# Embedding, first layer norm and token quantisation of a two-layer tower put into one stage that works by batch

**Profile.** The page is one execution under the profiler, slowest core; times in us unless marked ns, Lnnn a source line. Parts: engine busy times, 40 slices in busy tenths (PEclk is TensorE's granted clock), DMA queues, the critical chain, the costliest instruction groups (busy, mean ns, idle before and its releaser), DMA issues. The chain is left out here.

```text
span 1749.9 us, 27751 instructions
## 1 busy us (share of the span) xinstructions
PE 1168.3 (67%) x7405; PEld 656.6 (38%) x7448; DVE 1311.5 (75%) x2244; ACT 707.1 (40%) x1721; POOL 588.0 (34%) x984
## 2 busy tenths in 40 slices
PE   0004665467777599994688898659996999603860
PEld 0003444222222133332355555335554677503750
DVE  4698999788888699996989989369876686432532
ACT  0004222489999500001266667635443444101220
POOL 5342222443232100003256667645431222243016
PEclk9998768555555555556999999969998999756985
DMA  3436000111111111112222221050000000025965
GB/s 69 51 61 72 27 28 24 40 34 33 36 30 36 34 42 48 42 42 91 52 63 62 64 62 45 26 187 6 1 1 2 1 1 1 0 87 173 300 223 178
DMA packets 98386, 103.88 MB, mean 59 GB/s; under 512 B 13144, under 2 KB 94296, under 8 KB 98304
## 3 DMA queue, kind: packets, MB, share of 16 engines
q1 hardware_dynamic: 76240, 73.38, 15.4%
q0 software_dynamic: 4656, 12.72, 3.4%
q10 hardware_dynamic: 17408, 16.78, 2.9%
HBM read 68.10 MB, written 34.73 MB: 59 GB/s over the span
## 5 line engine op out<-in xcount | busy, mean ns | idle before, releaser
L887 DVE TENSOR_REDUCE neg_max<-PS 128x256 f32 (+3 forms) x512 | 385.9, 820 | 36.9 <-PE PS L808 34.8
L1333 DVE TENSOR_REDUCE m_q_max<-PS 128x4 f32<-128x512 f32 (+2 forms) x192 | 194.6, 1043 | 27.9 <-PE PS L1059 23.3
L920 ACT ACTIVATE PS<-PS,neg_max 128x384 f32<-128x384 f32 (+2 forms) x384 | 213.0, 560 | 3.2 <-DVE neg_max L887 0.6
L1304 ACT ACTIVATE m_probs<-PS 128x512 int8<-128x512 f32 (+1 forms) x352 | 175.2, 569 | 80.2 <-PE PS L1059 80.1
L1194 POOL CAST m_steps<-m_probs 128x2048 bf16<-128x2048 int8 (+3 forms) x128 | 165.7, 1322 | 116.7 <-ACT m_probs L1304 113.8
L804 PE MATMUL PS<-sa_qk 32*128 32x384 bf16 (+3 forms) x512 | 114.3, 443 | 71.5 <-ACT PS L920 62.9
L1052 PE MATMUL PS<-mq_other,mq_own 128*128 128x256 bf16 (+3 forms) x505 | 103.5, 308 | 51.0 <-DVE m_q_max L1333 39.6
L804 PE MATMUL PS<-sb_qk 32*128 32x256 bf16 (+3 forms) x512 | 114.2, 443 | 8.7 <-DMA sb_qk<-KT 6.2
L932 POOL TENSOR_TENSOR sa_narrow<-sa_narrow 128x256 f32<-128x256 f32 (+2 forms) x192 | 69.2, 361 | 149.6 <-ACT sa_narrow L914 120.2
L1052 PE MATMUL PS<-mk_other,mk_own 128*128 128x256 bf16 (+3 forms) x485 | 108.4, 298 | 10.7 <-ACT m_probs L1304 5.1
L808 PE MATMUL PS<-mask_k,ident 128*128 128x128 bf16 x512 | 101.2, 301 | 0.0
(11 more groups left out here) (433 smaller groups left out, 2649.5 us busy)
## 6 DMA issues: line engine op xcount, KB each, us to landing
e_w<-in_L_ffn_weights SPq DMA_DIRECT2D x64, 192.0 KB, 4.0
YS<-f_zero SPq DMA_DIRECT2D x16, 512.0 KB, 6.6
e_y<-YS ACTq DMA_DIRECT2D x32, 256.0 KB, 4.8
RS<-e_res ACTq DMA_DIRECT2D x32, 256.0 KB, 4.3
sa_qk<-QT SPq DMA_DIRECT2D x32, 128.0 KB, 2.1
sa_qk<-KT SPq DMA_DIRECT2D x32, 128.0 KB, 2.1
sb_qk<-QT SPq DMA_DIRECT2D x32, 128.0 KB, 2.1
sb_qk<-KT SPq DMA_DIRECT2D x32, 128.0 KB, 2.1
```

The costliest lines, as they stand in the source:

```text
L887: nc.vector.tensor_reduce(out[:, t, bass.ds(b * HG + hg, 1), h:h + 2].rearrange("p g h -> p (g h)"), g.PS[:, 2 * (u % SETS):2 * (u % SETS) ...
L920: last = nc.scalar.activation(bank, bank, ACT.Exp, bias=at(out), accum_out=at(sums))
L1304: nc.scalar.activation(key_tile(probs, h, t)[:, heads[0]:heads[-1] + 1], g.PS[:, WEIGHED + at % 3, 0:len(heads) * w].rearrange("p (n c) -> ...
L1333: v.tensor_reduce(out=q_max[:, half, t, hg * HG + heads[0]:hg * HG + heads[-1] + 1], in_=banks.rearrange("p b (n c) -> p b n c", c=w) if p ...
```

**Starting point.**

| | us |
|---|---|
| median of 3 runs | 1749.79 (1749.28 to 1751.68) |
| the profiled execution's own time | 1751.81 |
| its span | 1749.9 |
| VectorE busy | 1311.5 (75%) |
| TensorE matmuls busy | 1168.3 (67%) |
| ScalarE busy | 707.1 (40%) |
| GpSimd busy | 588.0 (34%) |

**Task.**

```python
def _dmd_dequant(x):
    half = float(1 << BITS - 1)                # BITS = 8
    s1 = _max_scale_rp(x, -2)                  # power of two above the largest of each column
    x = x / s1[..., None, :]
    s2 = _max_scale_rp(x, -1)                  # and then of each row
    x = x / s2[..., None]
    q = jnp.clip(jnp.round(x * half), -half, half - 1.0)
    return s1[..., None, :] * q * (s2 / half)[..., None]

def qmatmul(x, y):
    return jnp.matmul(_dmd_dequant(x), _dmd_dequant(y))

# _L0_attn_ref
qkv = qmatmul(hidden_states.reshape(-1, E), w_attn) + b_attn
...
out = qmatmul(out.reshape(-1, E), w_proj) + b_proj

# reference(x, ...), x is 8 x 512 tokens, E = 256
h = _L0_tok_ref(x, L0_tok_weights)             # positions from the tokens, one table row each
h = h + _L0_attn_ref(_layernorm(h, axis=-1), L0_attn_w_attn, L0_attn_b_attn, L0_attn_w_proj, L0_attn_b_proj)
h = h + _L0_ffn_ref(_layernorm(h, axis=-1), L0_ffn_w_gate, L0_ffn_w_up, L0_ffn_w_down)
h = h + _L1_attn_ref(_layernorm(h, axis=-1), L1_attn_Wq, L1_attn_bq, ...)
h = h + _L1_ffn_ref(_layernorm(h, axis=-1), L1_ffn_router_w, L1_ffn_router_b, ...)
```

**Change tried.** The first three stages become one, `embed_and_quantise`.

- Weights: TensorE turns both matrices into PSUM, VectorE takes the column maxima there along the free dimension, and TensorE spreads the scales and their inverses to all partitions by products with a column of the identity. No `partition_all_reduce` is left in the kernel.
- Gathers: GpSimd issues those of batches 0 to 5, makes the pad rows and the norm's scales of these batches, issues the gathers of batches 6 and 7, makes the small copies that the weight fold needs, and then the scales of batches 6 and 7 and the bias rows.
- Norm: the reciprocal deviation is worked out on GpSimd by `first_scales`, which the kernel has for its later norms, in place of the root on ScalarE and the chain on VectorE. ScalarE normalises all tiles, with scale and offset as operands.
- Quantisation of tokens: column maxima are taken batch by batch on VectorE, turned and spread by TensorE. The tiles are then worked in four rounds of two batches: multiply by the inverse column scale (read from PSUM), row maxima, lift on ScalarE, clip and round on VectorE.
- The column scale of the tokens is multiplied into the rows of the quantised weights WA, no longer into the quantised tokens.

The core of the diff, with whole removed functions left out (they stand above):

```diff
@@ -63,67 +63,132 @@
...
-def constants_and_tokens(nc, g, tokens, table, wa, wp, w_attn, w_proj):
+def embed_and_quantise(nc, g, a, X, XQ, xs, pads):
...
+        EARLY, PAIR = 6, 2
+        matrices = ((0, 3 * E), (3 * E, 4 * E))
 
         @block.sync
         def _(sp):
-            sp.dma_start(tok[:], tokens).then_inc(tokens_in, 16)
-            sp.dma_start(wa[:], w_attn.rearrange("(c p) n -> p c n", p=P)).then_inc(w_in, 16)
-            sp.dma_start(wp[:], w_proj.rearrange("(c p) n -> p c n", p=P)).then_inc(w_in, 16)
-            sp.wait_ge(w_in, 32)
+            sp.dma_start(tok[:], a["x"]).then_inc(tokens_in, 16)
+            for n, name in enumerate(("L0_attn_w_attn", "L0_attn_w_proj")):
+                lo, hi = matrices[n]
+                sp.dma_start(W[:, :, lo:hi], a[name].rearrange("(c p) n -> p c n", p=P)).then_inc(w_in, 16)
+
+        norm_chain = Chain(nc.gpsimd, ln_chain)
+
+        def scales(pool, lo, hi):
+            pool.wait_ge(counted, hi * TB)
+            first_scales(nc, pool, norm_chain, g, lo, 1, hi - lo, ln)
+            part = slice(lo * TB, hi * TB)
+            norm_chain.go(nc.gpsimd.tensor_tensor(offset[:, part], g.mean[:, part], g.rstd[:, part], ALU.mult))
+            norm_chain.wait()
+            nc.gpsimd.tensor_single_scalar(offset[:, part], offset[:, part], -1.0, ALU.mult).then_inc(scaled, 1)
 
...
         @block.gpsimd
         def _(pool):
             st = Steps(pool, made)
...
+            def gather(batches):
+                for t in range(batches[0] * TB, batches[-1] * TB + TB):
+                    nc.gpsimd.indirect_dma_start(out=g.H[:, t, :], out_offset=None, in_=a["L0_tok_weights"],
+                                                 in_offset=bass.IndirectOffsetOnAxis(ap=rows[:, t:t + 1], axis=0)
+                                                 ).then_inc(gathered[t // TB], 16)
+
             pool.wait_ge(rows_ready, 1)
+            gather(range(EARLY))
+            st = Steps(pool, padded)
+            for n, first in enumerate((3, 0)):
+                st.link(nc.gpsimd.memset(pads[:, n], 1.0))
+                st.link(nc.gpsimd.affine_select(out=pads[:, n], in_=pads[:, n], compare_op=ALU.is_ge, fill=0.0,
+                                                base=-first, pattern=[[0, S]], channel_multiplier=1))
+                st.link(nc.gpsimd.affine_select(out=pads[:, n], in_=pads[:, n], compare_op=ALU.is_ge, fill=0.0,
+                                                base=first + 2, pattern=[[0, S]], channel_multiplier=-1))
+            scales(pool, 0, EARLY)
+            gather(range(EARLY, B))
+
+        @block.tensor
+        def _(pe):
+            pe.wait_ge(made, 5)
+            pe.wait_ge(pos_ready, 1)
+            for t in range(TB):
+                last = nc.tensor.transpose(g.PS[:, 0, t * B:(t + 1) * B], pos[:, t * P:(t + 1) * P], g.identf[0:B, 0:B])
+            last.then_inc(pos_turned, 1)
+            pe.wait_ge(w_in, 32)
+            for j in range(NW):
+                for e in range(EC):
+                    last = nc.tensor.transpose(g.PS[:, 1 + j // 2, j % 2 * E + e * P:j % 2 * E + (e + 1) * P],
+                                               W[:, e, j * P:(j + 1) * P], g.identf[:])
...
+            pe.wait_ge(wc_ready, 1)
+            nc.tensor.transpose(g.PS[0:2 * NW, 5, 0:P], wc[:].rearrange("p k j -> p (k j)"), g.identf[:]).then_inc(wc_turned, 1)
+            pe.wait_ge(wc_copied, 1)
+            for k in range(2):
+                for j in range(NW):
+                    n = k * NW + j
+                    last = nc.tensor.matmul(g.PS[:, 1 + n // 4, n % 4 * P:(n % 4 + 1) * P],
+                                            g.identf[0:2 * NW, n:n + 1].broadcast_to([2 * NW, P]), w_rows[:],
+                                            start=True, stop=True, skip_group_check=True)
+            last.then_inc(w_spread, 1)
+            pe.wait_ge(w_done, 2)
+
...
+        w_row = lambda k, lo, hi: g.PS[:, 1 + 2 * k:3 + 2 * k, :].rearrange("p b n -> p (b n)")[:, lo:hi]
+
+        @block.scalar
+        def _(act):
+            act.wait_ge(wc_turned, 1)
+            nc.scalar.activation(w_rows[:], g.PS[0:2 * NW, 5, 0:P], ACT.Copy).then_inc(wc_copied, 1)
+            act.wait_ge(w_lift_ready, 1)
+            for n, (lo, hi) in enumerate(matrices):
+                for e in range(EC):
+                    nc.scalar.activation(W[:, e, lo:hi], W[:, e, lo:hi], ACT.Copy, scale=w_inv[:, n, e:e + 1], bias=ROUND
+                                         ).then_inc(w_lifted, 1)
+
+        def counts(dve, b):
+            dve.wait_ge(gathered[b], 16 * TB)
+            for t in range(b * TB, b * TB + TB):
+                nc.vector.bn_stats(g.stats[:, t, :], g.H[:, t, :]).then_inc(counted, 1)
 
...
@@ -140,103 +205,118 @@
             dve.wait_ge(pos_turned, 1)
             nc.vector.tensor_copy(rows[:].rearrange("p (b t) -> p t b", b=B),
                                   g.PS[:, 0, 0:T].rearrange("p (t b) -> p t b", b=B)).then_inc(rows_ready, 1)
+
+            st = Steps(dve, w_chain)
+            for n in range(2):
+                dve.wait_ge(w_turned, n + 1)
+                st.link(nc.vector.tensor_reduce(w_col[:, 4 * n:4 * n + 4], g.PS[:, 1 + 2 * n:3 + 2 * n, :].rearrange(
+                    "p b (j n) -> p (b j) n", n=E), AX, ALU.max, apply_absolute_value=True))
+            pow2_up(nc, st, wc[:, 0], wc[:, 1], w_col[:], EPS_Q, w_tmp[:])
+            dve.sem_inc(wc_ready, 1)
+            counts(dve, 0)
+            dve.wait_ge(w_spread, 1)
+            st.link(nc.vector.tensor_tensor(W[:], W[:], w_row(1, 0, 4 * E).unsqueeze(1).broadcast_to([P, EC, 4 * E]), ALU.mult))
+            for n, (lo, hi) in enumerate(matrices):
+                st.link(nc.vector.tensor_reduce(w_max[:, n], W[:, :, lo:hi], AX, ALU.max, apply_absolute_value=True))
+            pow2_up(nc, st, w_scale[:], w_inv[:], w_max[:], EPS_Q, w_part[:])
+            st.link(nc.vector.tensor_single_scalar(w_inv[:], w_inv[:], 128.0, ALU.mult))
+            dve.sem_inc(w_lift_ready, 1)
+            st.link(nc.vector.tensor_single_scalar(w_scale[:], w_scale[:], 1.0 / 128, ALU.mult))
+            counts(dve, 1)
+            counts(dve, 2)
+            dve.wait_ge(w_lifted, 2 * EC)
+            st.link(nc.vector.tensor_scalar(W[:], W[:], ROUND + 127.0, ROUND, ALU.min, ALU.subtract))
+            for n, out in enumerate((g.WA, g.WP)):
+                lo, hi = matrices[n]
+                for e in range(EC):
+                    last = nc.vector.scalar_tensor_tensor(out=out[:, e], in0=W[:, e, lo:hi], scalar=w_scale[:, n, e:e + 1],
+                                                          in1=w_row(0, lo, hi), op0=ALU.mult, op1=ALU.mult)
+                last.then_inc(w_done, 1)
+            for b in range(3, EARLY):
+                counts(dve, b)
+
+        fold_weights(nc, g, [a["L1_attn_" + n] for n in ("Wq", "Wk", "Wv", "Wo")],
+                     [a["L1_attn_" + n] for n in ("bq", "bk", "bv", "bo")], block, c)
+
+        @block.gpsimd
+        def _(pool):
+            scales(pool, EARLY, B)
+
+        bias_rows(nc, g, a["L0_attn_b_attn"], block, c)
+
+        @block.sync
+        def _(sp):
+            sp.wait_ge(padded, 6)
+            for n, dst in enumerate((g.QT, g.KT)):
+                sp.dma_start(dst.rearrange("g (h r) c -> r (g h) c", r=STRIP)[HD:STRIP],
+                             pads[:, n].unsqueeze(1).broadcast_to([HD, NG * HG, S])).then_inc(g.pads_in, 16)
 
         @block.tensor
         def _(pe):
+            pe.wait_ge(col_ready, 1)
+            for e in range(EC):
+                last = nc.tensor.transpose(g.PS[:, 0, e * P:(e + 1) * P], col[:, e * P:(e + 1) * P], g.identf[:])
+            last.then_inc(col_turned, 1)
+            pe.wait_ge(inv_ready, 1)
+            nc.tensor.transpose(g.PS[0:EC, 1, 0:P], x_inv[:], g.identf[:]).then_inc(inv_turned, 1)
+            pe.wait_ge(inv_copied, 1)
+            for e in range(EC):
+                last = nc.tensor.matmul(g.PS[:, 2, e * P:(e + 1) * P], g.identf[0:EC, e:e + 1].broadcast_to([EC, P]), x_row[:],
+                                        start=True, stop=True, skip_group_check=True)
+            last.then_inc(inv_spread, 1)
+
...
+        @block.scalar
+        def _(act):
+            for b in range(B):
+                act.wait_ge(scaled, 1 if b < EARLY else 2)
+                for t in range(b * TB, b * TB + TB):
+                    nc.scalar.activation(X[:, t], g.H[:, t], ACT.Identity, scale=g.rstd[:, t:t + 1], bias=offset[:, t:t + 1]
+                                         ).then_inc(normed, 1)
+            act.wait_ge(inv_turned, 1)
+            nc.scalar.activation(x_row[:], g.PS[0:EC, 1, 0:P], ACT.Copy).then_inc(inv_copied, 1)
+            for b in range(B):
+                act.wait_ge(lift_ready, b // PAIR + 1)
+                for t in range(b * TB, b * TB + TB):
+                    nc.scalar.activation(X[:, t], X[:, t], ACT.Copy, scale=x_s2i[:, t:t + 1], bias=ROUND).then_inc(lifted, 1)
 
         @block.vector
```

(109 more changed lines are left out.)

119 lines of the change are left out of this document (1 added, 118 removed).

**Forecast.** The stage before the first token diagonal (155.9 us), mostly VectorE in series, was taken as the bound; the new order ends it at 128, a gain of 28 us, less 2 for sharing: 1724 us, between 1712 and 1738.

**Outcome.** Change in run time: -0.89%.

The changed kernel takes 1739.63 us (median of 7 runs, 1732.0 to 1743.8), the kernel before, run beside it, 1755.55 us (7 runs, 1749.28 to 1760.23). The ratio is 0.9911, 95% interval 0.9890 to 0.9932: 15.9 us or 0.9% faster. The forecast was 1724 us, 26 us faster, with a range that ended at 1738.

A forecast was written before the change was run, and what follows sets the result against it.

The forecast's parts named there:

- when the norm can start: ScalarE's normalising, behind the weight fold whose last step needs GpSimd after the late gathers (end 65 us): starts near 67 us.
- the 128 of the sum: End of the stage from tokens to quantised rows: 128 us in place of 155.9, a gain of 28 us before sharing.
- the landing of the late rows: Last eight gathers end at 65 us; VectorE's statistics of the last batches end at 79, with no wait for rows.
- The first norm scales: GpSimd, after the early gathers: pad rows, some 4 us, and 24 small operations of about 0.35 us; ready at 54 us.
- The 24 early gathers: GpSimd's gathers from 10.3 us, at 1.35 us each, end near 43 us.
- From the start of the norm to the statistics of the last two batches: VectorE by batch: 1.7 us a reduction plus 0.3 for the maximum, four batches, 2.7 us of statistics; 67 to 79 us.
- The second scales: GpSimd's norm scales of the last batches, after their statistics at 79 us: end at 87 us.
- From them to the start of the rounds: Second scales 87 us, last tiles 91, last maximum 93, turned and spread column scales 97, then the rounds.
- The four rounds with their end: Token quantisation: multiply 2.3 us, row maxima the same, small steps 1.4, rounding 1.2; 29 us, plus 2 for ScalarE's last lifts.
- Sharing between VectorE and GpSimd: GpSimd's bias rows beside VectorE in the last rounds: 2 us taken off the gain.
- The named way to slower: Pad stores hold up the last gathers by 15 us, 17 us of bias rows wholly on top: 1755 us; slower 0.04.

**Why the forecast had the direction and missed the size.**

**The main cause of the gain: the gathers of the table rows no longer wait for GpSimd's reduction of the weights.** Before, GpSimd made the column maxima of the weights by two partition reductions between its gathers. The first held the ninth gather to 31.3 us, 11.0 us after the eighth had ended (8.0 us idle, 2.8 us for the reduction), the last gather was issued at 64.5, and the statistics of all tiles ended at 72.6. With the weights quantised as in the changed kernel (column maxima by TensorE turns) and nothing else of the change, the last gather is issued at 50.3, the statistics end at 59.8, and the first token diagonal, which closes the stage, starts at 143.2 us in place of 155.9: 12.8 of the 15.5 us that the whole change brings there. In time it is a ratio of 0.9942 (interval 0.9922 to 0.9962) against 0.9911, about two thirds of the gain. The 19.9 and 10.1 us that VectorE stood still for the reductions are gone with them, but they are not the price: in that kernel VectorE waits 13.3 us for rows instead. Whether all gathers issued ahead of the reductions would do as well was not run.

Of the rest of the change, moving the tokens' column scales into the weights is worth 5.6 us of the start (7.1 from the start of the norm on). Norm and quantisation by batch, with the column scales left in the tokens, end 2.8 us later than the old stages do behind the new weights (146.0 against 143.2). The part with most of the new code had so far brought nothing: what it saved on VectorE went into new waits.

**The step that failed: when the norm can start.** The forecast saw that ScalarE's normalising sits behind the last step of the weight fold, and that this step needs GpSimd behind the late gathers. It had these gathers end at 65 us and the norm start at 67, which leaves 2 us for the two copies on GpSimd and no term for TensorE's products between them and ScalarE. Measured, the gathers ended at 66.8, the copies at 67.5, the products took until 74.0, and the norm started at 74.3: 7.5 us where 2 stood. With the 1.8 us by which the gathers ended late these are 7.3 of the 10.4 us by which the stage ended later than forecast (140.4 against 130, the 128 of the sum and 2 for sharing). TensorE's granted clock in that stretch, columns us, busy of PE, PEld, DVE, ACT and POOL, PEclk, DMA share, GB/s, in the changed kernel and then with the copies moved ahead:

```profile
67.00:74.00 7.00, 6.34 (x20) 5.08 (x20) 0.04 (x1) 0.04 (x1) 0.53 (x2) 0.50 0.95 141
```

```profile
46.00:50.00 4.00, 3.33 (x20) 2.78 (x20) 1.83 (x5) 0.45 (x2) 1.77 (x8) 1.00 0.82 99
```

The same 20 products took 6.3 us at the granted clock of 0.50, the lower level of 1.2 GHz, after TensorE had been idle since 45.7 us, and 3.3 us at 1.00, 2.4 GHz, about 1 us behind the fold's other products. So 3.0 of the 6.3 us are the clock, the rest is plain work that had been left out.

**A second term stood at nothing behind it: the landing of the late rows.** The forecast had the statistics of the last two batches end at 79 us, 14 us after the last gather, and let nothing wait for the rows. With the two copies moved ahead of the norm's first scales the norm starts 18.9 us earlier, at 55.4, and the stage ends only 5.2 us earlier (ratio 0.9872): the last rows are there at 81.7 us, 17.4 us after their gather was issued at 64.3. In the changed kernel that gather is issued at 65.8, so an estimate from these numbers has its rows near 83 and the statistics no earlier than near 84.6, even with a norm that starts at 67 as forecast. So the 7.3 us are what the chain lost at this step and not what its repair alone gives back.

**The smaller terms.** The first norm scales were ready at 56.8 us where 54 stood. The 24 early gathers ended at 41.1 and not 43, but GpSimd then waited 4.7 us for statistics of rows that had not landed, a wait that the sum left out. The sum itself is off there: 24 operations of 0.35 us and 4 us of pad rows behind 43 make 55, not 54; they took 0.30 us each. From the start of the norm to the statistics of the last two batches the forecast had 12 us and the trace 14.1, as a column reduction takes 1.9 us and the maximum 0.43 undisturbed. The second scales took 6.7 us where 8 stood. From them to the start of the rounds it was 14.5 us where 10 stood: of the 4.5 us more, 1.5 is the stretch of two maxima beside GpSimd, and 1.2 is the multiply of the weights by the column scales, which had no term and ended at 109.5, after the spread scales were there at 108.4. The four rounds with their end took 30.8 us, where 31 stood.

**Sharing between VectorE and GpSimd was put in the wrong place, and its size came out right by luck.** The forecast took 2 us off for it, in the last rounds, from eight lifts on VectorE in the kernel before. With GpSimd's bias rows moved away from the end of the column maxima the stage ends 2.1 us earlier: 3.2 us less from the second scales to the rounds, and 1.1 us more for a maximum that now stands beside them. But the rounds themselves are not touched, since the bias rows end at 110.0 and the rounds begin at 109.6; what was stretched are two maxima (0.43 to 1.03 and 1.35 us) and the multiply of the weights (0.88 to 3.09). The Trainium skill, "SBUF — State Buffer", section "SBUF: two separate sides", says that the two engines share one pair of ports and that this is "an exclusive lock, not a bandwidth split". The trace agrees where it can be seen: beside operations of the bias rows of 0.8 to 1.6 us each, the maxima and the multiply ended 0.2 to 0.3 us after the neighbour beside them had, while the column reductions beside them stayed at 1.90 to 1.94.

**The named way to slower was real and cost nothing in the changed kernel.** The forecast feared that the pad stores would hold up the last gathers by 15 us. They do so by 12: the eight late gathers land in 16.6 us (median) beside 4 MB of pad stores and in 4.9 without. Yet with the stores held back alone the stage ended at 140.38 in place of 140.40, because VectorE first had the four batches that the late fold had pushed back, and came to the late rows only at 85.6 us. With the fold's copies made early instead, this second wait comes out: VectorE stands 13.7 us for the late rows. Both edits together bring 17.3 us (the diagonal at 123.1, ratio 0.9815), more than the 5.2 and 0.0 of each alone: two waits that lay one behind the other. The Trainium skill, "DMA: Bandwidth & Descriptors", section "Queues, rings and completion order", says that each DMA engine takes turns between its queues packet by packet. The trace agrees so far as the gathers were slowed threefold and not held until the stores, 44.8 us for the second of them, were through.

**The time itself** came out above the range (1739.63 against 1738). The forecast subtracted 26 us from 1749.79; the kernel before, run beside the changed one, had a median of 1755.55, so that 15.9 us of gain and a higher level of both lie in that number. Taken off 1749.79 the 15.9 us would give 1733.9, inside the range. What the forecast had wrong is the size of the gain, 26 us against 15.9.

**To carry to other kernels.**

When a new order puts small operations of several jobs into one queue, follow each queue as a line: what starts late is often a large job behind one copy that waits for a third engine. The engine in between needs its own term in the sum; here its products took 6.3 us at the clock that it had after idling, and 3.3 at the other. Before a wait is taken away, look for the one that hides behind it, and try the two removals alone and together. And where a change bundles several parts, run the simplest part alone first: here it carried 12.8 of 15.5 us of the start of the next stage.

**What the runs showed of the hardware.**

- In the kernel before, the first partition reduction of GpSimd cost 8.0 us of idle time ahead of it and 2.8 us itself; the second, of a third of the width, had no such idle time and took 1.1. Why the first has it the trace doesn't show; it fell into the gathers and held them up.
- Gathers issued 1.26 us apart without a break landed more slowly than those with pauses: median 6.7 us for the first 24 of the changed kernel and 6.0 for all 32 in the kernel with the weights' part alone, against 4.6 before. The cause was not tested apart. With the weights' part alone the last gather was issued 14.2 us earlier, and the statistics ended 12.8 us earlier.
- Eight gathers beside two stores of 2 MB each landed in 16.6 us (median), and in 4.6 to 4.9 with the stores held until they had landed.
